# Output projection of slots 0 to 2 by seven block products, and two query heads per slot projected one slot later

**Trace summary.** How to read it: one execution, slowest core, us unless ns; L and a number is a source line. 1 busy time by engine, 2 the same in 40 slices (tenths; PEclk the granted TensorE clock), 3 DMA queues, 4 the chain that set the end, 5 groups by cost and what they waited for, 6 DMA issues and landing times.

```text
span 3741.7 us, 56095 instructions; the slowest of 8 cores (3724.7 to 3741.7 us)
## 1 busy us (share of the span) xinstructions
PE 3632.8 (97%) x18039; PEld 1630.7 (44%) x18396; DVE 2238.7 (60%) x3002; ACT 1351.7 (36%) x1812; POOL 1185.9 (32%) x1222
## 2 busy tenths in 40 slices
PE   7899999999999999999999999999999999999999
PEld 3444344444443344444444444444444444444444
DVE  4677556453523637756755765866665665664664
ACT  3356456656688823213212212212211221221221
POOL 3133013111210013343343344344334334334334
PEclk9999999999999999999999999999999999999999
DMA  9135853651351176666566566579567557557557
GB/s 159 35 57 105 201 110 74 172 116 23 78 104 46 55 199 122 124 150 121 102 152 119 102 147 124 102 161 226 86 115 154 85 109 158 88 96 167 91 85 186
DMA packets 167256, 440.02 MB, mean 118 GB/s; under 512 B 15040, under 2 KB 35648, under 8 KB 166720
## 3 DMA queue, kind: packets, MB, share of 16 engines
q0 software_dynamic: 96032, 297.83, 46.3%
q1 hardware_dynamic: 70944, 138.57, 10.8%
HBM read 637.67 MB, written 71.30 MB: 189 GB/s over the span
## 4 chain that ended last, share of the span: by engine, by line
PE 88%; DVE 3%; issue 3%; DMA 2%; ACT 2%; POOL 1%; DVEq 0%; ACTq 0%; POOLq 0%; SPq 0%
PE ps L1891 60%; PE ps L1332 14%; PE ps L1379 5%; PE ps L1343 5%; PE ps L1392 2%; DMA xa<-xg 1%; ACT probs L1430 1%; DMA scr_o<-op 1%; PE ps L1361 0%; DMA raw<-wg 0%; POOL t1a L1738 0%; PE ps L1292 0%; DVE yc L1529 0%; PE ps L1419 0%; DMA op<-xo 0%
## 5 line engine op out<-in xcount | busy, mean ns | idle before, releaser
L1430 ACT ACTIVATE probs<-ps 128x1024 bf16<-128x1024 f32 (+1 forms) x576 | 542.9, 949 | 297.0 <-PE ps L1343 288.2
L1976 ACT ACTIVATE m<-ps 128x512 f32<-128x512 f32 x192 | 114.6, 597 | 1098.0 <-PE ps L1891 1098.0
L1891 PE MATMUL ps<-xa,scomb 128*128 128x512 bf16 x2011 | 481.0, 379 | 1.9
L1891 PE MATMUL ps<-xa,raw 128*128 128x512 bf16 x2001 | 479.4, 380 | 2.9 <-issue 0.6
L1891 PE MATMUL ps<-gt,raw 128*128 128x512 bf16 x2009 | 464.9, 381 | 7.8 <-DVE fr L2112 3.1
L1891 PE MATMUL ps<-xt,raw 128*128 128x512 bf16 x2010 | 461.5, 379 | 4.5 <-DVE gt L2084 2.5
L1853 POOL TENSOR_TENSOR m<-m,m 128x512 f32<-128x512 f32 x192 | 275.4, 1435 | 524.2 <-ACT m L1987 524.2
L1891 PE MATMUL ps<-gt,scomb 128*128 128x512 bf16 x1503 | 349.0, 379 | 1.8
L1379 PE MATMUL ps<-probs,vT 128*128 128x512 bf16 (+7 forms) x1249 | 317.2, 342 | 21.7 <-DVE yc L1529 14.1
L1343 PE MATMUL ps<-qy,kT 128*128 128x512 bf16 (+7 forms) x1235 | 314.9, 342 | 11.6 <-ACT probs L1430 6.6
L1891 PEld LDWEIGHTS ps<-gt,raw 128*128 128x128 bf16 x2048 | 201.0, 98 | 250.7 <-issue 11.7
(11 more groups left out here) (193 smaller groups left out, 4326.1 us busy)
## 6 DMA issues: line engine op xcount, KB each, us to landing
raw<-wg POOLq DMA_DIRECT2D x128, 512.0 KB, 7.5
raw<-wu POOLq DMA_DIRECT2D x128, 512.0 KB, 7.3
raw<-wd POOLq DMA_DIRECT2D x128, 512.0 KB, 8.6
fs<-scr_o SPq DMA_DIRECT2D x64, 512.0 KB, 11.4
ring<-wq POOLq DMA_DIRECT2D x48, 512.0 KB, 6.3
ring<-scr_wo POOLq DMA_DIRECT2D x48, 512.0 KB, 5.4
scr_o<-fs SPq DMA_DIRECT2D x48, 512.0 KB, 10.9
op<-xo SPq DMA_DIRECT2D x64, 256.0 KB, 7.3
```

The source lines that it names most:

```text
L1430: e.activation(probs[st.n % NPROB][:, 0:st.ncol], ps[:, (k % 2) * 1024:(k % 2) * 1024 + st.ncol], AF.Exp, scale=SCALE).then_inc(a_ex, 1)
L1891: mm = e.matmul(bank(x), weights(k, m, i), moving(kind, m, i), start=m in (1, 2, 3) and i == 0, stop=i == 7, skip_group_check=m > 3)
L1976: e.activation(m3[:, :], bank(x), AF.Copy).then_inc(a_sn, 1)
```

**Starting point.**

- time, median of 3: 3742.82 us (3740.54 to 3749.38)
- span of the profiled execution: 3741.7 us
- TensorE busy: 3632.8 us, 97%
- VectorE busy: 2238.7 us, 60%
- ScalarE busy: 1351.7 us, 36%
- GpSimd busy: 1185.9 us, 32%
- residual additions after wo (64): first at 368.9 us, last at 1395.8 us
- one of them, median: 0.692 us
- TensorE waiting for VectorE at projection matmuls, 180 to 1400 us: 1.8 us once, and 1.0 us for the rope

**Reference program.**

```
x = x + attention(layernorm(x)) @ wo       # 16 query heads, 4 key heads, causal, RMS-normed q and k
x = x + (silu(h @ wg.T) * (h @ wu.T)) @ wd.T   # h = layernorm(x), hidden width 8192
```

**Modification.** For slots 0 to 2 the output projection is computed in blocks: output rows in pairs of 128 (i = 0 to 7), heads in pairs, and the 512 tokens in two halves of 256. Seven products of eight matmuls with 256 columns each replace, per output pair, the two units of 16 matmuls with 512 columns. Some products take sums or differences of blocks of wo (the "forms"), others sums or differences of attention outputs. The forms are made by VectorE during slot 0 (WA, WM, WD), stored to DRAM (scr_wf, with raw blocks in scr_wo) and loaded two to a ring piece for each slot. The sums of attention outputs (EB) go to xb, eb1 and eb2. A product's result is combined with the residual by six VectorE operations (OD), one copy (OC, ScalarE for slots 0 and 1, VectorE for slot 2) and one GpSimd addition (OG) per pair. Slot 3's projection stays as it was (units P). The queries of the last two heads of the next slot are projected in that slot's own window. The fill counts a product matmul as half a matmul, and the statistics units stand earlier among the output pairs.

```
+FIRST, SECOND = (3, 2, 1), (4, 5, 6, 7)
+FREED = {7: 6, 6: 5}
+        def product(j, i, m):
+            if self.forms % 2 == 0:
+                self.form_piece = piece("o", [])
+            self.pieces[self.form_piece][1].append((i, m))
+            both, last = (6, 7) if i % 2 == 0 else (7, 6)
+            u = unit("O", j, i, m, self.form_piece, last if m in (1, 6) else both, m in (1, 3))
...
-        def wo(j, lo=0, hi=DK):
-            for dt in range(lo, hi):
-                self.group_end["O", j] = unit("O", j, dt, 0, piece("o", dt))
+        def wo(j, lo=0, hi=NPAIR):
+            for i in range(lo, hi):
+                for m in FIRST + SECOND:
+                    product(j, i, m)
...
             for h in range(NH):
                 self.q_unit[j + 1, h] = unit("Q", j + 1, h, 0, piece("q", h))
...
-            self.window_end.append(len(self.units))
+                if h == NH - LATE - 1:
+                    self.window_end.append(len(self.units))
...
+                        if un.kind == "O" and un.half in SECOND:
+                            e.wait_ge(v_oa, v_oa_at[un.num, {4: 1, 5: 1, 6: 2, 7: 4}[un.half]])
...
+                        if un.kind == "O":
+                            e.wait_ge(v_eb, NPAIR * un.g + dk + 1)
+                            at = 256 if un.half in (2, 4, 7) else 0
+                            mm = e.matmul(dst[:, at:at + 256], lhsT, rhs, start=un.half in (1, 3) and dk == 0,
+                                          stop=dk == NPAIR - 1, skip_group_check=un.half not in (1, 3))
...
+                    if k == 1:
...
+                        tt(d[:, :], x, d[:, :], ALU.subtract).then_inc(v_oa, 1)
+                    elif k == 2:
+                        e.wait_ge(p_og, q + 1)
+                        tt(o[:, 0:256], z, o[:, 0:256], ALU.add).then_inc(v_oa, 1)
+                    elif k == 3:
+                        tt(o[:, 256:768], bank(both.bank), o[:, 256:768], ALU.add).then_inc(v_oa, 1)
+                    elif k == 4:
+                        e.wait_ge(v_oa, v_oa_at[q, 2])
+                        tt(o[:, 0:256], o[:, 0:256], x, ALU.subtract).then_inc(v_oa, 1)
+                    elif k == 5:
+                        tt(o[:, 768:1024], z, o[:, 768:1024], ALU.add).then_inc(v_oa, 1)
+                    else:
+                        e.wait_ge(v_oa, v_oa_at[q, 4])
+                        tt(o[:, 0:256], y, o[:, 0:256], ALU.add).then_inc(v_oa, 1)
...
+                    if it[0] == "WA":
...
+                        tt(wf[0][:, :], a[:, 0:1024], a[:, 1024:2048], ALU.add)
+                        tt(wf[1][:, :], b[:, 0:1024], b[:, 1024:2048], ALU.add).then_inc(v_wf, 1)
+                    elif it[0] == "WM":
...
+                        tt(a[:, 1024:2048], a[:, 1024:2048], b[:, 1024:2048], ALU.subtract)
+                        tt(b[:, 0:1024], b[:, 0:1024], a[:, 0:1024], ALU.subtract).then_inc(v_wm, 1)
+                    else:
...
+                        tt(wf[0][:, :], a[:, 0:1024], b[:, 1024:2048], ALU.add).then_inc(v_wf, 1)
```

More of the change, by code:

```diff
@@ L30 @@
 NTAIL = 8
-STAT_AT = 8
+STAT_AT = 4
+LATE = 2
+LATE0 = 2
 NSUM = 4
@@ L262, in make_units @@
         self.last_in = dict(at_bank)
+        self.raw_piece = {}
+        late = []
         for h in range(NH):
@@ L265, in make_units @@
             self.q_unit[0, h] = unit("Q", 0, h, 0, w)
+            if h < NH - LATE0:
+                self.q_unit[1, h] = unit("Q", 1, h, 0, w)
+                self.q_pair[0, h] = self.q_pair[1, h] = pair("Q01", 0, h)
+            else:
+                late.append((h, w))
+                if h % 2:
+                    self.q_pair[0, h - 1] = self.q_pair[0, h] = pair("Q", 0, h - 1)
+            if h % 2:
+                for dt in (h - 1, h):
+                    self.raw_piece[dt] = piece("w", dt)
+                    if h < NH - LATE0:
+                        self.piece_end[self.raw_piece[dt]] = self.q_unit[1, h]
+        self.window_end = [len(self.units)]
+        for h, w in late:
             self.q_unit[1, h] = unit("Q", 1, h, 0, w)
-            self.q_pair[0, h] = self.q_pair[1, h] = pair("Q01", 0, h)
-        self.window_end = [len(self.units)]
+            if h % 2:
+                self.q_pair[1, h - 1] = self.q_pair[1, h] = pair("Q", 1, h - 1)
+                for dt in (h - 1, h):
+                    self.piece_end[self.raw_piece[dt]] = self.q_unit[1, h]
         for j in (1, 2):
@@ L367, in load_piece @@
         self.loaded += 1
+        name, what = self.pieces[w]
+        if w >= RING and self.pieces[w - RING][0] == "w":
+            self.force_forms(self.pieces[w - RING][1] // 2, False)
+        if name == "o" and w < self.units[self.group_end["O", 0]].piece + 1:
+            self.force_forms(max(i for i, m in what), True)
         self.add("LW", w)
+        if name == "w" and what % 2:
+            self.add("WR", what // 2)
         self.pool(0, 1.0)
-        self.at_piece[w] = self.dma(self.t, 4.8)
+        self.at_piece[w] = self.dma(self.t, 2.0 if name in "op" else 4.8)
     def load_x(self, g):
@@ L407, in rm @@
             self.pairs_done = p + 1
+            if p == len(self.pairs) - 1:
+                self.release(2)
         self.push(ready, ("sq", p), sq)
@@ new lines, in after_product, with op @@
+    def after_product(self, un):
+        q, m, t = un.num, un.half, self.t
+        def op(k, us, ready=t):
+            self.add("OD", q, k)
+            self.at_o[q, k] = self.dve(ready, us)
+        if m == 2:
+            self.add("OC", q)
+            if un.g < NS - 2:
+                op(1, 0.5, self.act(t, 0.45))
+            else:
+                self.dve(t, 0.45)
+                op(1, 0.5)
+            self.add("OG", q)
+            self.at_og[q] = self.pool(self.at_o[q, 1] + 0.1, 1.5)
+            if 1 <= q < NPAIR * (NS - 1) - 1:
+                self.old(q + 1)
+        elif m == 1:
+            ready = max(t, self.at_og[q])
+            self.at_o[q, 2] = ready + 0.5
+            self.push(ready, ("od", q), lambda: op(2, 0.4, ready))
+        elif m == 5:
+            self.force(("od", q))
+            op(3, 0.7)
+            op(4, 0.4)
+        elif m == 6:
+            op(5, 0.4)
+            self.free[un.u] = self.tv
+        elif m == 7:
+            op(6, 0.4)
+            self.free[un.u] = self.tv
+            self.add("OST", q)
+            if un.a == 2 and un.g < NS - 1:
+                self.squares(un.g + 2)
+            if q == NPAIR * (NS - 1) - 1:
+                self.old(q + 1)
+                self.add("OLD", 2 * q + 4)
@@ new lines, in old, with release, forms_of, fn @@
+    def old(self, q):
+        for o in (2 * q, 2 * q + 1):
+            self.add("OLD", o)
+    def release(self, j):
+        self.may_form[j] = True
+        for n, i in enumerate(self.held[j]):
+            self.push(self.t + 1.3 * n, ("eb", j, i), self.forms_of(j, i))
+        self.held[j] = []
+    def forms_of(self, j, i):
+        def fn():
+            if i:
+                self.force(("eb", j, i - 1))
+            self.add("EB", j, i)
+            self.at_eb[j, i] = self.dve(0, 1.2)
+        return fn
@@ new lines, in force_forms, with form_chain, sums, mids @@
+    def force_forms(self, i, last):
+        for n in range(i + 1):
+            self.force(("wa", n))
+            self.force(("wm", n))
+            if n < i or last:
+                self.force(("wd", n))
+    def form_chain(self, i):
+        def sums():
+            if i:
+                self.force(("wm", i - 1))
+                self.force(("wd", i - 1))
+            self.add("WA", i)
+            self.dve(0, 1.4)
+            self.push(self.tv + 3.0, ("wm", i), mids)
+        def mids():
+            self.add("WM", i)
+            self.dve(0, 1.6)
+            self.push(self.tv + 12.0, ("wd", i), diag)
+        def diag():
+            self.add("WD", i)
+            self.dve(0, 0.7)
+            if i == NPAIR - 1:
+                self.old(0)
+                self.old(1)
+        self.push(self.t + 1.0, ("wa", i), sums)
@@ L535, in square, with first_weights @@
+    def first_weights(self):
+        self.free_parts += 1
+        if self.free_parts == 2:
+            for i in range(2 * NRAW):
+                self.add("FP", i)
     def square(self, g, dk):
@@ L688, in heads_of, with pairs_of @@
             if hd not in self.ym_at:
-                return dk
+                return hd - (NS - 1) * NH
             if self.ym_at[hd] > self.t:
                 if not forced:
-                    return dk
-                self.t = self.ym_at[hd]
+                    return hd - (NS - 1) * NH
+                self.t = self.ym_at[hd]
+        return hi
+    def pairs_of(self, u, lo, hi, forced):
+        g = self.units[u].g
+        for dk in range(lo, hi):
+            if forced and (g, dk) not in self.at_eb:
+                if g * NH + 2 * dk + 1 not in self.sums_done:
+                    return dk
+                for hd in (g * NH + 2 * dk, g * NH + 2 * dk + 1):
+                    self.force(("sel", hd))
```

(55 more changed lines are left out.)

359 lines of the change are left out of this document (270 added, 89 removed).

**After the run.** Slower: a run takes 2.1% more time than it did.

| | time, us | ratio |
|---|---|---|
| before | 3740.73 (3739.54 to 3749.38, 5 executions) | |
| changed | 3820.37 and 3823.94 | 1.0212 (95% interval 1.0192 to 1.0232) |

What follows compares the result with a forecast made beforehand. TensorE was taken to bound the kernel up to 1,400 us. 3742.8 us, less 20.7 for removed matmuls, plus 3 for TensorE's waits in slot 0 and 5 for waits within pairs, gave 3730 us, range 3718 to 3750.

Steps and rivals of the forecast that it cites:

- Seven products take away 32 matmuls of 0.216 us per slot, 20.7 us in all: Output projection of three slots on TensorE: work worth 224 matmuls replaces 256, saving 6.9 us per slot, 20.7 us in all.
- The forms cost VectorE 28 us in slot 0, and TensorE 3 us: Slot 0: forms add about 28 us to VectorE, attention-output sums some 8; VectorE nearly full, TensorE loses 3 us waiting.
- Waits between the products of a pair, 5 us: Inside each output pair, products 4 and 7 wait for ScalarE or VectorE: 0.2 us left at 24 pairs, about 5 us.
- DMA moves no more than now: DMA traffic, full at 365 to 420 us: claimed to be no more than before, with no time added.
- The two late heads only move 6.9 us over each seam: Seams between slots: two late query heads only move 6.9 us of TensorE work at each, with no net cost.
- The strongest way to be slower: 0.2 us for each product and 8 us at the seam, 3764 us: Product waits and full VectorE in slot 0 cost 42 us, giving 3764 us; chance of slower 0.16.

**Why the prediction was wrong.**

It said 3730 us (3718 to 3750); the changed kernel took 3820 and 3824 us, against 3741 us before. Main cause: making the forms of wo (sums and differences of its blocks) during slot 0. It holds up the queries' rope on VectorE and the loads of the queries' weights on GpSimd, because each of eight turns loads raw blocks into the ring, adds, stores, and frees the ring's places only when the last store has landed. The 16th head, the end of slot 0, came at 424.9 us instead of 366.2 us (medians of the cores). Without stores and additions it came at 374.3 us and the kernel took 3772 to 3778 us: making the forms cost 50.6 us there, and about 47 of the 80 us in all. The additions brought the head to 396.5 us, the stored bytes to 400.6 us, and waiting for these stores to 424.9 us.

Two things stay open in this. It was not tried apart what VectorE's waits and what the ring's waits cost of the 24.3 us. Nor what part of the additions' 22.2 us is VectorE's own work and what part the ring places held longer: with the stores gone, GpSimd still waited 31.0 us for the last additions before it loaded query weights.

The other 33 us or so are there without making the forms. With neither stores nor additions the profiled core was 9.6 us later than before at the 16th head, gained 10.4 us in slot 1, lost 11.1 and 14.4 us in slots 2 and 3 and 9.4 us behind the last head.

- *Seven products take away 32 matmuls of 0.216 us per slot, 20.7 us in all.* The matmuls came as counted, and not much slower: 14 of 256 columns took 1.53 us in a row, 0.109 us each, in the chain of the kernel after:

```profile
447.35 1.53 PE ps L1607 x14
```

  Between heads 32 and 48 the wo matmuls kept TensorE busy for 60.2 us (the two groups below) where it was 62.9 us before, between heads 48 and 64 for 81.7 us where it was 90.8 us.

```profile
L1607 PE MATMUL ps<-qy,ring 128*128 128x256 bf16 x256 | 33.7, 272 | 5.3 <-DMA ring<-scr_wf 5.3
...
L1607 PE MATMUL ps<-eb,ring 128*128 128x256 bf16 x192 | 26.5, 278 | 0.2
```

  These are busy times of groups that overlap with others, so they bound the gain roughly. All of TensorE's busy time between heads 32 and 48 fell from 352.3 to 347.7 us, 4.6 us, where 6.9 were expected. Between heads 48 and 64 it rose from 298.8 to 303.7 us, but 28 matmuls of the late heads, 6.0 us, had come in, which leaves a gain of 1.1 us. So the gain is there in part, and it was given back.

- *The forms cost VectorE 28 us in slot 0, and TensorE 3 us.* This is the step that failed: the 3 us were 50.6. VectorE's work itself was nearly right, 34 us (the row that it was taken from gives 24 us for the 40 additions, the sum had 28); groups of VectorE in slot 0, kernel after (count, busy us, mean ns, idle before):

```profile
L1969 DVE TENSOR_TENSOR ring<-ring,ring 128x1024 bf16<-128x1024 bf16 x8 | 10.8, 1354 | 0.0
L1964 DVE TENSOR_TENSOR wf<-ring 128x1024 bf16<-128x1024 bf16 x8 | 6.5, 817 | 0.0
L1968 DVE TENSOR_TENSOR ring<-ring,ring 128x1024 bf16<-128x1024 bf16 x8 | 6.0, 755 | 0.2
L1963 DVE TENSOR_TENSOR wf<-ring 128x1024 bf16<-128x1024 bf16 x8 | 5.5, 692 | 32.5 <-DMA scr_wf<-wf 32.5
L1972 DVE TENSOR_TENSOR wf<-ring,ring 128x1024 bf16<-128x1024 bf16 x8 | 5.5, 687 | 0.1
```

  Beyond 0.69 us for each of the 40 additions, the surplus is in the seven that started while GpSimd was at an addition of its own: six took about 1.75 us and one 1.21 us, the 33 others 0.68 to 0.69 us. One of the six:

```profile
191.94 1.69 POOL L2108 TENSOR_TENSOR t1b<-t1b,t2a 128x512 f32<-128x512 f32 x1 [0.62 <-DVE t2a L1871]
...
192.42 1.75 DVE L1969 TENSOR_TENSOR ring<-ring,ring 128x1024 bf16<-128x1024 bf16 x1
```

  But the work was priced as a load on an engine with free time, 143 of 185 us, and not as waits in an engine that works in order. The line of the group with 32.5 us idle shows them: so long did VectorE stand before eight additions that take 5.5 us. The round trip through DRAM had no term in the sum at all, nor had the ring, whose six places now held raw blocks too. The 16th head came 59 us later, although TensorE had some 5.5 us less to do ahead of it: 7 products of 256 columns lay there instead of 29 of the output projection's matmuls of 512.

- *TensorE's clock.* It had no term either. TensorE's waits in slot 0 were up to 7.7 us long, the mean granted clock there was 0.88, and it was busy 189.9 us for what took 174.8 us at 0.99 without the forms. Behind the 7.7 us wait the granted clock was 0.50 (1.2 GHz) for 6 us, after 1.00 before it. The Trainium skill, "TensorE: Matmul & The Clock Gate", section "HAM oscillation — how this bites in real kernels", describes a loop whose waits for DMA send the array back to half rate each time; the trace agrees for this wait, which was for VectorE, with 12 matmuls in 5.28 us behind it and 2.75 us before it.

- *Waits between the products of a pair, 5 us.* Too small. TensorE stood idle 23.1 us between heads 32 and 48 (370.8 - 347.7) where it was 11.5 before, and 20.8 us between heads 48 and 64 where it was 11.8. The waits with a name in slot 2 are 5.3 us for loads of forms, 6.2 us instead of 2.5 for the copy of a head's values, and 3.3 us instead of none for ScalarE's reciprocals. That they come from the additional work of combining the products is argued from the order of the engines; no run took this apart. The two slots took 21 us longer than before, and 28 us longer than expected: slot 2 should have gained 6.9 us, and slot 3 nothing, since it took over the two late heads. Making the forms has no part in it, for with neither stores nor additions the two slots took 699.9 us, against 695.3 in the changed kernel and 674.4 before. With the late heads put back they took 683.8 us, 9.4 us more than before where 13.8 less was due: 23 us against this term's 5.

- *DMA moves no more than now.* It moved 477.9 MB where it had moved 440.0: the stored forms are 10.5 MB, and a slot's products read 56 blocks of 256 KB where its projection had read 16 pieces of 512 KB. In slot 0 the DMA share rose from 0.39 to 0.65, as the raw blocks' traffic came there from the start of slot 1. Slot 1 took 286.4 us instead of 301.9, with the clock at 1.00 where it had been 0.94 just after the seam, but the moved traffic can claim little of it: with the late heads put back slot 1 took 297.6 us, also at 1.00. The term missed the end too: the feed-forward part's first weights were pushed from 1302 to 1405 us, on top of the residual and wo, and the stretch behind the last head grew by 12.1 us. Loading the residual earlier alone left that stretch at 66.2 us.

- *The two late heads only move 6.9 us over each seam.* Near for the whole, which took 3827 to 3838 us without them, but not slot by slot. Of the 32 matmuls of two heads none crossed the first seam, 20 the second and 28 the third: before the first seam TensorE did them from 382 to 407 us, ahead of the 16th head at 427 us, and output products went behind it instead. Without late heads slot 0 took 10.2 us longer on the slowest core (5.0 us by the median), slot 1 11.2 us longer where no change was due, and slots 2 and 3 together 11.5 us less. The 20 matmuls that left slot 1 are 4.3 us of its 11.2; why it gained the rest is open.

- *The strongest way to be slower: 0.2 us for each product and 8 us at the seam, 3764 us.* The right side for the wrong reason; it had the full VectorE but not the waits that VectorE itself would make.

**What to carry to other kernels.**

Preparing operands for later inside a tightly filled stretch is not priced by the busy time of the engine that prepares them alone, but also by what its queue stands behind: write down for each wait in that queue which DMA must have landed, and which work of the critical path is next in the same queue. If a buffer is shared with the critical path's loads, its turn (load, work, store landed) must be shorter than the use it delays, or the new work needs places of its own; such places were not tried here. Sending the last store of a turn earlier gave 6.7 us of 50.6 at the 16th head and planning the last addition earlier 0.6, though the trace shows it moved by 2.4 us only; dropping the waits gave 24.3 us, dropping stores and additions 50.6.

**What the runs showed of the hardware.**

- A 256 KB store was done 2.9 us after its issue with one 512 KB store beside it, and 6.3 us after it with a 512 KB load of wo and two such stores beside it: issued 3 us earlier, it ended at the same 209 us.
- A VectorE addition of 1024 bf16 columns with both sources in SBUF took about 1.75 us in all six cases in which it started 0.5 us into a GpSimd addition of 1.7 us, and 1.21 us when it started 0.6 us into one of 1.25 us. It took 0.68 to 0.69 us in the 33 other cases of slot 0, among them those that had started 0.1 us ahead of GpSimd's.
- The same 18.9 MB of stores in slot 0 (eight times two of 512 and five of 256 KB; DMA share 0.65 in the changed kernel) put the 16th head back by 4 us when nobody waited for them and by 28 us when VectorE and the ring did.
- A wait of 7.7 us of TensorE was followed by 12 matmuls at half rate (5.28 us for 2.75 us, granted clock 0.50 for 1.00). Over slot 0 TensorE's busy time was 15 us longer at a mean clock of 0.88 than at 0.99, of the 53 us by which the 16th head of the profiled cores differed.
